# Routing without a normalised copy: centred gate weights, roots by group on ScalarE, other group lengths

### Which function is being tuned?

```python
def _layernorm(x, axis=-1, eps=1e-05):
    m = jnp.mean(x, axis=axis, keepdims=True)
    v = jnp.var(x, axis=axis, keepdims=True)
    return (x - m) / jnp.sqrt(v + eps)
...
    # N = 6250 rows, D = 256, E = 8 experts
    x = h.reshape(T, D)
    logits = x @ gate_w + gate_b
    probs = jax.nn.softmax(logits, axis=-1)
    idx = jnp.argmax(probs, axis=-1)
    prb = jnp.take_along_axis(probs, idx[:, None], axis=1)[:, 0]
    one_hot = jax.nn.one_hot(idx, E, dtype=jnp.float32)
    pos = (jnp.cumsum(one_hot, axis=0) * one_hot).sum(-1).astype(jnp.int32) - 1
    kept = pos < C
    pos_safe = jnp.where(kept, pos, C)
    buf = jnp.zeros((E, C, D), dtype=h.dtype).at[idx, pos_safe].set(x, mode='drop')
...
x = x + _L0_ffn_ref(_layernorm(x, axis=-1)[None], ...)[0]
```

### What was edited?

The mean is taken out of the gate weights' columns once (a sum over the rows of the weights by TensorE, a subtraction by VectorE), so that TensorE turns the unnormalised rows and the gate's logits need only the factor of the reciprocal root. VectorE's normalised copy and GpSimd's power go; ScalarE takes square roots by group, and VectorE inverts them and multiplies the logits by them in `picks`. GpSimd scatters each group as soon as its slots are there. The six groups have 2, 4, 5, 5, 5 and 4 pairs instead of 4, 5, 5, 4, 4 and 3.

```diff
--- before.py
+++ after.py
@@ -1735,19 +1735,22 @@
 
     W = 2 * NODES_T
     PAIRS = NT // 2
-    ENDS = (4, 9, 14, 18, 22, PAIRS)
+    ENDS = (2, 6, 11, 16, 21, PAIRS)
     STARTS = (0,) + ENDS[:-1]
     SPAN = 2 * max(b - a for a, b in zip(STARTS, ENDS))
-    PICKED = {5: 0, 10: 1, 15: 2, 19: 3, 23: 4}
-    PLACED = {7: 0, 12: 1, 17: 2, 21: 3}
-    PER_PAIR, LOT = 2, 5
+    PICKED = {3: 0, 7: 1, 12: 2, 17: 3, 22: 4}
+    PLACED = {4: 0, 8: 1, 13: 2, 18: 3, 23: 4}
+    LOT = 5
     with ExitStack() as scope:
         tin = sb(nc, scope, "tin", [NODES_T, 4, 2, D])
         inv = sb(nc, scope, "inv2", [NODES_T, NT])
-        xn = sb(nc, scope, "xn2", [NODES_T, 2, 2, D])
+        raw = sb(nc, scope, "raw_logit", [NODES_T, SPAN, EXPERTS])
+        std = sb(nc, scope, "std2", [NODES_T, NT])
+        gate_c = sb(nc, scope, "gate_c", [P, 2, EXPERTS])
         xT = sb(nc, scope, "xT2", [P, 2, 2, W])
         stats = sb(nc, scope, "stats2", [NODES_T, 2, 6])
-        var = sb(nc, scope, "var2", [NODES_T, 2, 2])
+        var = sb(nc, scope, "var2", [NODES_T, NT])
+        total_b = sb(nc, scope, "gate_total", [P, EXPERTS])
         logit = sb(nc, scope, "logit", [NODES_T, NT, EXPERTS])
         top = sb(nc, scope, "top", [NODES_T, NT])
         pick = sb(nc, scope, "pick", [NODES_T, SPAN, EXPERTS])
@@ -1770,7 +1773,8 @@
         pC = [ps(nc, scope, f"rC{k}") for k in range(4)]
         s = m.sem
         inn = [s(f"route_in{u}") for u in range(4)]
-        added, var_ready, rstd_ready, xn_ready = s("route_added"), s("route_var"), s("route_rstd"), s("route_xn")
+        added, var_ready, std_ready = s("route_added"), s("route_var"), s("route_std")
+        gate_sum, gate_ready = s("gate_sum"), s("gate_centred")
         xT_done, xT_ready, gate_done, own = s("route_xT_done"), s("route_xT_ready"), s("gate_done"), s("route_dve")
         made, masked, logits_read = s("route_consts"), s("route_mask"), s("logits_read")
         hot_ready, counted, exp_done = s("hot2_ready"), s("counted"), s("gate_exp")
@@ -1809,39 +1813,31 @@
                     pool.affine_select(out=tri[:, :], in_=tri[:, :], compare_op=ALU.is_ge, fill=0.0, base=0,
                                        pattern=[[1, NODES_T]], channel_multiplier=-1).then_inc(made, 1)
 
-                def scatter(t):
-                    g = next(g for g in range(len(ENDS)) if t < 2 * ENDS[g])
-                    lot = t // LOT
-                    if lot >= 2 and t % LOT == 0:
-                        pool.wait_ge(scattered[lot % 2], 16 * LOT * (lot // 2))
-                        pool.sem_inc(m.hold, 1)
+                constants()
+                for g in range(len(ENDS)):
+                    a, b = tiles(g)
                     pool.wait_ge(slots_ready, g + 1)
                     pool.sem_inc(m.hold, 1)
-                    pool.indirect_dma_start(
-                        out=m.xbuf[:, :], out_offset=bass.IndirectOffsetOnAxis(ap=slot_i[:, t:t + 1].bitcast(U32), axis=0),
-                        in_=m.acc[:, t, 0:XCOLS], in_offset=None, bounds_check=EXPERTS * SLOTS - 1, oob_is_err=False
-                    ).then_inc(scattered[lot % 2], 16)
-
-                constants()
-                placed = away = 0
-                for p in range(PAIRS):
-                    pool.wait_ge(var_ready, p + 1)
-                    pool.tensor_tensor(m.acc[:, 2 * p:2 * p + 2, RSTD], var[:, p % 2, :],
-                                       m.half[0:NODES_T, :].to_broadcast([NODES_T, 2]), ALU.pow).then_inc(rstd_ready, 1)
-                    if p - 1 in PLACED:
-                        placed = 2 * ENDS[PLACED[p - 1]]
-                    upto = min(away + PER_PAIR, placed)
-                    for t in range(away, upto):
-                        scatter(t)
-                    away = upto
-                for t in range(away, NT):
-                    scatter(t)
+                    for t in range(a, b):
+                        lot = t // LOT
+                        if lot >= 2 and t % LOT == 0:
+                            pool.wait_ge(scattered[lot % 2], 16 * LOT * (lot // 2))
+                            pool.sem_inc(m.hold, 1)
+                        pool.indirect_dma_start(
+                            out=m.xbuf[:, :], out_offset=bass.IndirectOffsetOnAxis(ap=slot_i[:, t:t + 1].bitcast(U32), axis=0),
+                            in_=m.acc[:, t, 0:XCOLS], in_offset=None, bounds_check=EXPERTS * SLOTS - 1, oob_is_err=False
+                        ).then_inc(scattered[lot % 2], 16)
                 for u in range(2):
                     pool.wait_ge(scattered[u], 16 * sum(t // LOT % 2 == u for t in range(NT)))
 
             @block.vector
             def _(dve):
                 me = Chain(dve, own)
+                dve.wait_ge(gate_sum, 1)
+                me.done(dve.tensor_scalar(total_b[:, :], pC[0][:, 0:EXPERTS], 1.0 / D, None, ALU.mult))
+                me.wait()
+                for c in range(2):
+                    dve.tensor_tensor(gate_c[:, c, :], m.gate_w[:, c, :], total_b[:, :], ALU.subtract).then_inc(gate_ready, 1)
                 me.done(dve.tensor_scalar(inv[:, :], m.acc[:, :, D], 1e-30, None, ALU.max))
                 me.wait()
                 me.done(dve.reciprocal(inv[:, :], inv[:, :]))
@@ -1861,16 +1857,7 @@
                     for k in range(2):
                         me.done(dve.bn_aggr(m.acc[:, 2 * p + k, MEAN:MEAN + 2], stats[:, k, :]))
                     me.wait()
-                    dve.tensor_scalar(var[:, p % 2, :], m.acc[:, 2 * p:2 * p + 2, RSTD], EPS, None, ALU.add).then_inc(var_ready, 1)
-
-                def normalise(p):
-                    dve.wait_ge(rstd_ready, p + 1)
-                    if p >= 2:
-                        dve.wait_ge(xT_done, p - 1)
-                    for k in range(2):
-                        t = 2 * p + k
-                        dve.tensor_scalar(xn[:, p % 2, k, :], m.acc[:, t, 0:D], m.acc[:, t, MEAN:MEAN + 1], m.acc[:, t, RSTD:RSTD + 1],
-                                          ALU.subtract, ALU.mult).then_inc(xn_ready, 1)
+                    dve.tensor_scalar(var[:, 2 * p:2 * p + 2], m.acc[:, 2 * p:2 * p + 2, RSTD], EPS, None, ALU.add).then_inc(var_ready, 1)
 
                 def picks(g):
                     a, b = tiles(g)
@@ -1881,11 +1868,17 @@
                     here = logit[:, a:b, :]
                     if g == 0:
                         dve.wait_ge(made, 6)
+                    dve.wait_ge(std_ready, g + 1)
+                    me.done(dve.reciprocal(m.acc[:, a:b, RSTD], std[:, a:b]))
+                    me.wait()
                     dve.wait_ge(gate_done, ENDS[g])
-                    me.done(dve.tensor_tensor(here, pL[g % 2][0:NODES_T, 0:n * EXPERTS].rearrange("p (t e) -> p t e", e=EXPERTS),
+                    me.done(dve.tensor_tensor(raw[:, 0:n, :], pL[g % 2][0:NODES_T, 0:n * EXPERTS].rearrange("p (t e) -> p t e", e=EXPERTS),
+                                              m.acc[:, a:b, RSTD:RSTD + 1].to_broadcast(wide), ALU.mult))
+                    me.wait()
+                    dve.sem_inc(logits_read, 1)
+                    me.done(dve.tensor_tensor(here, raw[:, 0:n, :],
                                               m.gate_bb[0:NODES_T, :].rearrange("p (a e) -> p a e", a=1).to_broadcast(wide), ALU.add))
                     me.wait()
-                    dve.sem_inc(logits_read, 1)
                     me.done(dve.tensor_reduce(top[:, a:b], here, AX, ALU.max))
                     me.wait()
                     me.done(dve.tensor_tensor(here, here, rep(top[:, a:b]), ALU.subtract))
@@ -1937,7 +1930,6 @@
                 for p in range(PAIRS):
                     if p + 1 < PAIRS:
                         add_up(p + 1)
-                    normalise(p)
                     if p in PICKED:
                         picks(PICKED[p])
                     if p in PLACED:
@@ -1951,13 +1943,13 @@
             @block.tensor
             def _(pe):
                 def turn_rows(p):
-                    pe.wait_ge(xn_ready, 2 * p + 2)
+                    pe.wait_ge(added, p + 1)
                     if p >= 2:
                         pe.wait_ge(xT_ready, p - 1)
                     for c in range(2):
                         for k in range(2):
                             ins = pe.transpose(pT[p % 2][:, c * W + k * NODES_T:c * W + (k + 1) * NODES_T],
-                                               xn[:, p % 2, k, c * P:c * P + P], m.ident[0:NODES_T, 0:NODES_T])
+                                               m.acc[:, 2 * p + k, c * P:c * P + P], m.ident[0:NODES_T, 0:NODES_T])
                     ins.then_inc(xT_done, 1)
 
                 def gate(p, g):
@@ -1968,7 +1960,7 @@
                         at = (2 * (p - STARTS[g]) + k) * EXPERTS
                         for c in range(2):
                             ins = pe.matmul(pL[g % 2][0:NODES_T, at:at + EXPERTS],
-                                            xT[:, p % 2, c, k * NODES_T:(k + 1) * NODES_T], m.gate_w[:, c, :],
```

(12 more changed lines are left out.)

### What does the profiler show before the change?

One profiled execution on the slowest core, in us unless ns is written; L12 is line 12 of the kernel. 1 busy time (PEld: TensorE's weight loads), 2 busy tenths in 40 slices (PEclk: granted clock), 3 DMA queues, 4 the chain that ended last, 5 costly groups with the idle time before them and its releaser, 6 DMA issues. The chain is left out here.

```text
span 3092.5 us, 59642 instructions
## 1 busy us (share of the span) xinstructions
PE 2561.9 (83%) x14583; PEld 1892.5 (61%) x14583; DVE 2113.0 (68%) x6072; ACT 1489.5 (48%) x4116; POOL 1829.9 (59%) x1929
## 2 busy tenths in 40 slices
PE   5878888888888887858878788887888863999998
PEld 4745655555555654746766676666767653666665
DVE  5457777777777777847777777777777883455555
ACT  2366776767777764654444454444444310221221
POOL 3277777777777773247777776776767455111111
PEclk8967778888877888978989898898989955999999
DMA  6766665656665663965555554555545265222320
GB/s 191 232 182 170 172 169 159 174 164 171 170 167 167 168 166 89 294 205 145 153 155 158 149 154 139 149 158 141 152 139 159 81 170 149 65 56 82 76 60 7
DMA packets 287216, 456.56 MB, mean 148 GB/s; under 512 B 75633, under 2 KB 201903, under 8 KB 286993
## 3 DMA queue, kind: packets, MB, share of 16 engines
q0 software_dynamic: 94800, 238.85, 28.8%
q1 hardware_dynamic: 175084, 199.83, 22.0%
q10 hardware_dynamic: 17108, 15.64, 1.7%
HBM read 374.20 MB, written 82.56 MB: 148 GB/s over the span
## 5 line engine op out<-in xcount | busy, mean ns | idle before, releaser
L1157 POOL DMA_INDIRECT conv_rows<-tab,idx_all x1664 | 1597.1, 960 | 567.2 <-issue 485.2
L1405 DVE TENSOR_TENSOR acc<-acc,ps_conv_pA 125x265 f32 (+1 forms) x1664 | 698.1, 420 | 370.2 <-PE ps_conv_pA L1508 246.9
L1508 PE MATMUL ps_conv_pA<-conv_wr,conv_hot 128*125 128x265 f32 x1664 | 612.9, 492 | 6.4 <-DVE acc L1405 3.4
L1508 PE MATMUL ps_conv_pA<-conv_rows,conv_hot 128*125 128x257 f32 x1664 | 547.9, 435 | 6.2 <-DVE acc L1405 4.4
L1508 PEld LDWEIGHTS ps_conv_pA<-conv_wr,conv_hot 128*125 128x125 f32 x1664 | 354.9, 233 | 118.0 <-issue 33.2
L1508 PEld LDWEIGHTS ps_conv_pA<-conv_rows,conv_hot 128*125 128x125 f32 x1664 | 320.7, 209 | 71.4 <-DVE acc L1405 15.5
L1191 ACT ACTIVATE conv_hot<-iota,dl_all 128x125 f32<-128x125 f32 x832 | 261.6, 385 | 105.5 <-PE ps_conv_pA L1508 101.2
L2187 POOL DMA_INDIRECT out_dram<-ye,who x64 | 79.3, 1240 | 385.3 <-DVE ye L2158 339.5
L1346 DVE TENSOR_TENSOR conv_wr<-conv_rows,ps_conv_pX 128x1056 f32<-128x1056 f32 x208 | 258.7, 1244 | 0.7 <-ACT ps_conv_pX L1200 0.7
L1342 DVE TENSOR_SCALAR conv_hot<-iota,dl_all,conv_ex 128x125 f32<-128x125 f32 x832 | 234.8, 352 | 2.2 <-ACT conv_ex L1200 0.7
L2094 PE MATMUL ps_eY<-w,hTe 128*125 128x256 f32 x1024 | 224.8, 380 | 0.8 <-issue 0.8
(11 more groups left out here) (292 smaller groups left out, 3723.9 us busy)
## 6 DMA issues: line engine op xcount, KB each, us to landing
conv_dl_b<-step_dl SPq DMA_DIRECT2D x104, 512.0 KB
conv_rows<-tab,idx_all POOLq DMA_INDIRECT x1664
w<-in_L_ffn_w_dram SPq DMA_DIRECT2D x16, 1024.0 KB
z_d<-skip_out SPq DMA_DIRECT2D x50, 224.0 KB
z<-z_d SPq DMA_DIRECT2D x25, 448.0 KB
xbuf<-zeros SPq DMA_DIRECT2D x50, 162.5 KB
conv_flags<-step_flag SPq DMA_DIRECT2D x468, 8.1 KB
xr<-xbuf SPq DMA_DIRECT2D x16, 455.0 KB
```

Of the source, the lines that this page charges most:

```text
L1157: pool.indirect_dma_start(out=rows[:, slot, k, :], out_offset=None, in_=table[:, :], in_offset=bass.IndirectOffsetOnAxis(ap=m.idx_all[:, n ...
L1405: dve.tensor_tensor(part, part, pA[(u * GROUP + k) % len(pA)][0:NODES_T, 0:W].rearrange("p (a c) -> p a c", a=1), ALU.add).then_inc(add_do ...
L1508: pe.matmul(pA[(u * GROUP + k) % len(pA)][0:NODES_T, 0:W], hot[:, k, :], rows[:, u % RING, k, 0:C] if folded else wr[:, q % 2, k % CHUNK, ...
```

### What were the times without the change?

| | before |
|---|---|
| median of 3 runs | 3091.45 us |
| profiled execution, its own time | 3094.2 us |
| its span | 3092.5 us |
| PE / DVE / ACT / POOL busy in the span | 83% / 68% / 48% / 59% |

### What was expected?

VectorE's hand-over of the last large groups, then GpSimd's owed scatters, bound the routing stage: slots at 2561 us, plus 1.5 and 27 us, end near 2590 instead of 2602.9 us. Forecast 3079 us, range 3074 to 3085 us.

### What happened to the run time?

New time over old: 0.9964, so close to no change.

The changed kernel takes 3078.66 us (median of 7 runs, 3073.39 to 3087.63) against 3091.45 us before (7 runs, 3090.24 to 3094.70). The ratio is 0.9964 with a 95% interval of 0.9952 to 0.9975, so 8 to 15 us are saved. The profiled execution took 3078.62 us, its span is 3076.9 us.

A forecast was written before the change was run, and what follows sets the result against it.

The forecast's parts named there:

- The step that the stage is set by VectorE's hand-over of slots and then by GpSimd's queue of scatters: Routing stage: fifth group's slots ready at 2559 us, 2561 with disturbance; GpSimd starts 1.5 us later, owes 18 scatters, 27 us.
- The sizes of the sum: VectorE in the routing stage: 2480.7 + 25 x 2.28 (pairs) + 5 x 2.27 (picking) + 5 x 1.98 (placing) = 2559 us.
- the 2 us set aside for disturbance: Routing stage: some 2 us added to VectorE's 2559 us, putting the fifth group's slots at 2561 us.
- both removals: Routing stage: normalised copy leaves VectorE, making a pair 2.28 us; power leaves GpSimd, 0.74 us a pair.
- The way in which the forecast could have failed: Routing stage: denser transfers or TensorE at 1.2 GHz hold a pair at 2.94 us, hand-over 16 us later, 3094 us; slower 0.03.
- the centring of the weights: Before the routing stage's first rows: centring the gate fits into the 2.64 us wait for them.
- ScalarE's roots: Routing stage: roots and table loads go to ScalarE, which is mostly idle; no time was added for them.
- The reciprocal and the multiplication: VectorE, each group in the routing stage: these and their waits add an estimated 0.65 us beside 1.62 us of picking.

### Why was the prediction right?

In what follows the stage is the routing stage, from VectorE's first row sum to the end of GpSimd's last scatter, in one profiled run of each kernel. The slots are the places in the experts' buffer that VectorE works out for a group of pairs; GpSimd cannot scatter the group's tiles without them.

**The main cause.** The kernel is faster because VectorE no longer writes a normalised copy of every pair of tiles. With that copy alone put back, read by nobody, the routing stage took 123.20 us instead of 107.48 us (122.20 us before) and the kernel 3094.99 us, the time of before (ratio 1.0006 [0.9997, 1.0016]).

**The step that the stage is set by VectorE's hand-over of slots and then by GpSimd's queue of scatters held.** In the changed kernel the slots of the fifth of the six groups are ready 79.82 us after the first row sum, 0.99 us later GpSimd starts on them, and 18 scatters, the fifth group's and the sixth's, take 26.67 us: 107.48 us. As forecast, the sixth group's slots came (2565.72 us) while GpSimd was busy with the fifth, which it was until 2574.50 us. With the copy put back the slots came 15.74 us later and the stage ended 15.72 us later, which is one for one.

**The sizes of the sum held.** A pair without the copy was taken as 2.28 us and measured 2.28 us. Five groups' picking of experts was put at 11.4 us and placing in slots at 9.9 us; the trace has 11.8 and 10.7 us. Groups of ten tiles cost a little more than the eight that were read (2.46 and 2.12 us where nothing was slow, against 2.33 and 1.99 us), but most of the difference is single instructions that took 0.42 to 0.50 us instead of 0.16 to 0.17 us. With the 2 us set aside for disturbance the slots were forecast 80.3 us after the start and came at 79.8 us. The end was forecast near 109.3 us (the terms add up to 108.8 us) and came at 107.5 us; the rest of the difference is the start of GpSimd behind the slots, 0.99 us and not 1.5 us, and scatters that took 26.67 us and not 27 us. A forecast of 12 to 13 us stands beside 14.72 us in the stage and 12.79 us between the medians (3091.45 and 3078.66 us). That the median lies 0.3 us from the forecast 3079 us is luck: the stage was shortened by some 2 us more than forecast, and the seven runs spread over 14.2 us.

**Freeing GpSimd was needed for a part of the gain, but brings little by itself.** With the powers and the two scatters a pair put back on GpSimd, and VectorE still without the copy, the stage took 112.25 us, 4.77 us more than in the changed kernel, and the kernel 3083.45 us. Its ratio to before, 0.9971 [0.9961, 0.9981], overlaps with the changed kernel's 0.9964 [0.9952, 0.9975], so the 4.77 us show in the trace alone. GpSimd then needs 3.71 us a pair where VectorE needs 3.16 us, and falls behind. The other way round, with GpSimd free but VectorE copying and the groups as before, the stage took 119.65 us and the time stayed (1.0002 [0.9992, 1.0011]). The prediction counted both removals and did not separate them. Of the 14.72 us, the copy's removal without GpSimd's brings 9.95 us (with the new lengths), GpSimd's without the copy's 2.55 us (with the old ones): each engine is the next limit of the other.

**The group lengths are no part of the gain.** With those of before in the changed kernel the stage took 105.70 us, 1.78 us less than with the new ones, and the kernel 3075.58 us (ratio 0.9962 [0.9946, 0.9978]). These intervals overlap too. Short first groups let GpSimd start 7.4 us earlier (18.46 instead of 25.84 us into the stage), and it spends them waiting for the second group (7.99 us). What counts is the last hand-over that GpSimd waits for, plus the scatters behind it: with the new lengths the fifth group's slots at 79.82 us and 18 scatters, with the old ones the fourth group's at 71.34 us and 22 scatters. There the fifth group's slots came 2.45 us before GpSimd was ready for them, which is why the copy's removal brings only 13.95 us of stage with the old lengths (119.65 to 105.70 us) although it brings the fifth group's slots 16.32 us forward.

**The way in which the forecast could have failed did not come about.** It was that denser transfers or TensorE at 1.2 GHz would hold a pair at the old 2.94 us. The DMA share rose from 0.64 to 0.76 in the main stretch, and the granted clock stayed at 0.50, which is 1.2 GHz; VectorE waited 1.93 us for rows, only ahead of the first row sum (so the centring of the weights fitted into that wait, as forecast), and 0.91 and 0.65 us for TensorE, only in the last group, while GpSimd was still busy with the fifth. TensorE's room was not large, though: where it runs freely, turned rows leave PSUM every 2.41 us, longer than VectorE's 2.28 us for a pair. A further cut of VectorE's work may meet this; no run tried it.

**ScalarE's roots held up nobody who mattered; the price of the move stands on VectorE.** The reciprocal and the multiplication that the move adds there were put at 0.65 us a group; picking eight tiles took 2.33 us instead of 1.62 us, 0.71 us more. ScalarE changes between roots and exponentials 12 times, 1283 ns each, 15.4 us in all. VectorE waited 0.93 us for a root, again only in the last group. The Trainium skill, page "ScalarE: Activation LUTs", section "What ACT_TABLE_LOAD costs", gives the same 1283 ns and adds a drain of about 1380 ns to each change of set. This trace agrees on the load and shows no such drain: a copy ends at 2483.75 us, the load starts at 2483.76, the root at 2485.05.

The timeline of ScalarE in the changed kernel:

```profile
2483.17 0.58 ACT L2008 COPY xT<-ps_rT 128x500 f32<-128x500 f32 x1 [1.76 <-PE ps_rT L1951]
2483.76 1.28 ACT L2002 ACT_TABLE_LOAD   x1
2485.05 0.21 ACT L2002 ACTIVATE std<-var 125x4 f32<-125x4 f32 x1
```

### What carries over to other kernels?

Where one engine produces work in groups and another works it off, write the end as the time of a hand-over plus the work owed behind it, and ask for each hand-over whether the consumer waits for it. Speeding up the producer pays one for one only while the consumer keeps up: here a copy of 0.65 us a pair was worth 14 to 16 us with GpSimd free and about 10 us with GpSimd's old loop (from one profiled run of each kernel). Choose the groups so that the largest of these sums, of hand-over and work owed behind it, is small, and not for an early first start.

### What was not expected?

Code that did not change varies between runs: the stage's first row sum started at 2480.72 us in the profiled run before and between 2475.97 and 2479.42 us in the five others, all with the same stages ahead of it. The seven runs of the changed kernel spread over 14.2 us, those of before over 4.5 us. With the group lengths of before, three of the five runs of the changed kernel lie at 3075.3 to 3075.6 us and two at 3084.0 and 3085.5 us. What varies was not looked into. The stage's length in the trace leaves out what lies ahead of the stage and behind it, but only one execution of each kernel was profiled, so how far the stage itself varies from run to run is not shown; a difference of 1 or 2 us in it should not be built on.

The interval between GpSimd's last scatter and the first row of the expert stage is not constant either: 17.09 us before, 17.85 us after, 18.4 to 18.6 us in the four experiments.
